# Attention of a fused transformer kernel: maxima and projections laid out by phases of one group and one query half

### What is the reference?

```python
q = (x @ Wq.T).reshape(b, t, 8, 32)
kv_latent = x @ Wkv_down.T
k = (kv_latent @ Wk_up.T).reshape(b, t, 8, 32)
v = (kv_latent @ Wv_up.T).reshape(b, t, 8, 32)
scores = jnp.einsum('bqhd,bkhd->bhqk', q, k) * 32 ** -0.5
attn = jax.nn.softmax(scores, axis=-1)
out = jnp.einsum('bhqk,bkhd->bqhd', attn, v).reshape(b, t, 256)
return out @ Wo.T
```

### What does the change do?

A phase is now one group and one query half, 8 units; there are eight. The maxima of a phase are 16 tiles instead of a group's 32. Only the first phase's are scanned ahead of the units; those of each next phase run beside the units of the phase before, 5, 5, 5, 5, 5, 4, 3 and 0 halves in its eight units, and their transpose to rows is in its last unit. The 16 projection steps of the second batch are spread over units 0 to 23, one or two a unit, and the output projection of batch 0 is in unit 39. Halves, rows, steps and output projection share one ring of three banks in program order. qst is laid out by query half. The reciprocals are cut in six parts in every phase, and the next FFN's first steps begin at unit 4 of group 3 instead of unit 1 and end at its unit 15 instead of 10.

```diff
-        TILES = HG * KT
+        TILES = HG * TT
...
-        qst = [sb(f"qst{g}", [P, HG, T], F32R) for g in range(NG)]
+        qst = [sb(f"qst{g}", [P, QC, HG, CH], F32R) for g in range(NG)]
...
-        BESIDE_LAST = {1: ("stats0",), 2: ("norm0",), 3: ("tr0", "xh0", "xl0"), 4: ("router0", "lg0"),
-                       5: ("stats1", "lt0", "sg0"), 6: ("rank0", "order0", "norm1"), 7: ("pair0",),
-                       8: ("comb0", "parts0", "ct0", "ce0"), 9: ("tr1", "xh1", "xl1"),
-                       10: ("router1", "lg1")}
+        BESIDE_LAST = {4: ("stats0",), 7: ("norm0",), 8: ("tr0", "xh0", "xl0"), 9: ("router0", "lg0", "stats1"),
+                       10: ("lt0", "sg0"), 11: ("rank0", "order0", "norm1"), 12: ("pair0",),
+                       13: ("comb0", "parts0", "ct0", "ce0"), 14: ("tr1", "xh1", "xl1"), 15: ("router1", "lg1")}
...
         UN = QC * KT
         STEPS = 16
         HALVES = 2 * TILES
-        PAIRS = NB * NG * UN // 2
-        MAX_FROM = {0: 0, 1: 2, 2: 4}
-        MAX_RATE = {0: 5, 1: 5, 2: 6}
-        MAX_OUT = {G: n + -(-HALVES // MAX_RATE[G]) for G, n in MAX_FROM.items()}
-        PROJECT_FROM = MAX_OUT[0]
-
-
-        HALF_SLOTS = (0, 1, 2, 3, 4, 5)
-        STEP_SLOTS = ((0, 0), (0, 1), (1, 2), (2, 3), (3, 4), (4, 6))
+        UNITS = NB * NG * UN
+        PHASES = UNITS // KT
+        PAIRS = UNITS // 2
         SC_BANKS = 3
         MAX_BANKS = (6, 7, 3)
-        PROJ_UNIT = 3
-
-        def beside(G, n):
-
-            halves = steps = ()
-            if G in MAX_FROM and MAX_FROM[G] <= n < MAX_OUT[G]:
-                i = MAX_RATE[G] * (n - MAX_FROM[G])
-                halves = tuple(range(i, min(i + MAX_RATE[G], HALVES)))
-            if G == 0 and n >= PROJECT_FROM:
-                i = 6 * (n - PROJECT_FROM)
-                steps = tuple(range(i, min(i + 6, STEPS)))
-            return halves, steps
+        HALF_RATE = (5, 5, 5, 5, 5, 4, 3, 0)
+        STEP_RATE = (1, 1, 0, 0, 1, 1, 1, 2, 1, 0, 0, 0, 1, 1, 1, 1, 0, 0, 0, 0, 1, 1, 1, 1)
+        OUT_UNIT = NG * UN + KT - 1
+
+        def items_of(at):
+
+            p, r = divmod(at, KT)
+            items = []
+            if p + 1 < PHASES:
+                first = sum(HALF_RATE[:r])
+                items += [("half", p + 1, first + k) for k in range(HALF_RATE[r])]
+                if r == KT - 1:
+                    items.append(("rows", p + 1, 0))
+            if at < len(STEP_RATE):
+                first = sum(STEP_RATE[:at])
+                items += [("step", 1, first + k) for k in range(STEP_RATE[at])]
+            if at == OUT_UNIT:
+                items += [("out", 0, 0), ("out", 0, 1)]
+            return items
+
+        ITEMS = [item for at in range(UNITS) for item in items_of(at)]
+        BANK_OF = {item: MAX_BANKS[k % 3] for k, item in enumerate(ITEMS)}
+        ITEM_SLOTS = ((0, 1), (1, 2), (2, 4), (4, 9))
...
+        def maxima_before(p):
+
+            return TILES + (p - 1) * HALVES if p else 0
...
-                    if b or g:
-
-                        sp.wait_ge(A1.mxr, maxima_before(NG * b + g))
+                    if g and b == 0:
+
+                        sp.wait_ge(A1.mxr, TILES - TT + 1)
                     if b:
 
                         sp.wait_ge(A1.ex, HG * UN * (NG * (b - 1) + g + 1))
...
-                if pair == PAIRS - 8:
+                if pair == PAIRS - 6:
                     pow_ln(F1B, 0)
-                if pair == PAIRS - 6:
+                if pair == PAIRS - 4:
                     pow_ln(F1B, 1)
...
             def project_step(b, m):
 
                 bank = project_bank(b, m)
-                if m >= project_banks(b):
-
-                    left = m - project_banks(b)
-                    if left < 2:
-                        pe.wait_ge(A1.xl, 2 * b + left + 1)
-                    elif left < 12:
-                        pe.wait_ge(A1.lo, 10 * b + left - 1)
-                    else:
-                        pe.wait_ge(A1.hi, 14 * b + left - 1)
+                if b == 0 and m >= 8:
+                    step_read(b, m - 8)
+                if b and m == 4:
+
+                    for j in range(HG):
+                        pe.wait_ge(A1.stg[j], 16 * 6 * 2)
                 kind, i = divmod(m - 4, 4)
                 g, h = divmod(i, 2)
                 o = ps[:, bank, :]
-                if b and m == 0:
-                    pe.wait_ge(A1.mte, 2)
...
             def max_tile(i):
 
-                j, qt = divmod(TILES - 1 - i, KT)
-                if qt == KT - 1:
+                j, qt = divmod(TILES - 1 - i, TT)
+                if qt == TT - 1:
                     pe.wait_ge(A1.stg[j], 16 * 6)
                 if i >= 4:
                     pe.wait_ge(A1.mxr, i - 3)
                 for half in range(2):
-                    last = mm(ps[:, 2 * (i % 4) + half, :], qst[0][0:KROWS, j, qt * P:(qt + 1) * P],
+                    last = mm(ps[:, 2 * (i % 4) + half, :], qst[0][0:KROWS, 0, j, qt * P:(qt + 1) * P],
                               kst[0][0:KROWS, j, half * CH:(half + 1) * CH], start=True, stop=True)
                 last.then_inc(A1.mxp, 1)
...
-            def max_half(G, i):
-
+            def bank_read(item):
+
+                k = ITEMS.index(item)
+                if k < 3:
+                    pe.wait_ge(A1.mte, 1)
+                    return
+                kind, a, i = ITEMS[k - 3]
+                if kind == "half":
+                    pe.wait_ge(A1.mxr, maxima_before(a) + i + 1)
+                elif kind == "rows":
+                    pe.wait_ge(A1.mte, a + 1)
+                elif kind == "step":
+                    step_read(a, i)
+                else:
+                    pe.wait_ge(A1.xu, i + 1)
+
+            def max_half(p, i):
+
+                G, qc = divmod(p, QC)
                 g, half = G % NG, i % 2
-                j, qt = divmod(TILES - 1 - i // 2, KT)
-                if qt == KT - 1 and half == 0:
+                j, k = divmod(TILES - 1 - i // 2, TT)
+                if qc == 0 and k == TT - 1 and half == 0:
                     pe.wait_ge(A1.stg[j], 16 * 6 * (G + 1))
-                if i == 0:
-                    pe.wait_ge(A1.mte, G)
-                if i >= 3:
-                    pe.wait_ge(A1.mxr, maxima_before(G) + i - 2)
-                mm(ps[:, MAX_BANKS[i % 3], :], qst[g][0:KROWS, j, qt * P:(qt + 1) * P],
+                mm(ps[:, BANK_OF["half", p, i], :], qst[g][0:KROWS, qc, j, k * P:(k + 1) * P],
                    kst[g][0:KROWS, j, half * CH:(half + 1) * CH], start=True, stop=True).then_inc(A1.mxp, 1)
 
-            def max_out(G):
-                pe.wait_ge(A1.m2, G + 1)
-                nc.tensor.transpose(ps[0:2 * TILES, 6, 0:P], m2[:, :], ident[:]).then_inc(A1.mt, 1)
+            def max_rows(p, bank):
+                pe.wait_ge(A1.m2, p + 1)
+                nc.tensor.transpose(ps[0:2 * TILES, bank, 0:P], m2[:, :], ident[:]).then_inc(A1.mt, 1)
+
+            def out_half(h, bank):
+                pe.wait_ge(A1.ao, 2 * NG)
+                ao = seq[:, 0:2 * T].rearrange("p (g t) -> p g t", g=NG)
+                for t in range(TT):
+                    c = slice((h * TT + t) * P, (h * TT + t + 1) * P)
+                    for g in range(NG):
+                        last = mm(ps[:, bank, t * P:(t + 1) * P], ao[:, g, c], a1o[:, g, :], start=(g == 0), stop=(g == NG - 1))
+                last.then_inc(A1.pj, 1)
+
+            def beside_scores(item):
+
+                bank_read(item)
+                kind, a, i = item
+                if kind == "half":
+                    max_half(a, i)
+                elif kind == "rows":
+                    max_rows(a, BANK_OF[item])
+                elif kind == "step":
+                    project_step(a, i)
+                else:
+                    out_half(i, BANK_OF[item])
...
             def attend(G):
-                pe.wait_ge(A1.mrow, 16 * MROWS * (G + 1))
                 for n in range(UN):
-
-                    halves, steps = beside(G, n)
                     at = G * UN + n
-
-                    def between(k):
-                        if k in HALF_SLOTS and HALF_SLOTS.index(k) < len(halves):
-                            max_half(G + 1, halves[HALF_SLOTS.index(k)])
-                        for m in steps[slice(*STEP_SLOTS[k])]:
-                            project_step(1, m)
-
-                    for j in range(3):
+                    if n % KT == 0:
+                        pe.wait_ge(A1.mrow, 16 * MROW_DMAS * (at // KT + 1))
+                    items = items_of(at)
+                    for j in range(HG):
                         scores(G, n, j)
-                        if j == 1 and n == MAX_OUT.get(G):
-                            max_out(G + 1)
-                        between(j)
+                        for item in items[slice(*ITEM_SLOTS[j])]:
+                            beside_scores(item)
                         if j == 1 and at % 2 and at > 1:
                             prob_sums(at // 2 - 1)
```

(158 more changed lines are left out.)

### Where does the old version spend its time?

How to read it: one execution, slowest core, us unless ns; L and a number is a source line. 1 busy time by engine, 2 the same in 40 slices (tenths; PEclk the granted TensorE clock), 3 DMA queues, 4 the chain that set the end, 5 groups by cost and what they waited for, 6 DMA issues and landing times.

```text
span 884.5 us, 11581 instructions
## 1 busy us (share of the span) xinstructions
PE 761.7 (86%) x3400; PEld 465.0 (53%) x3435; DVE 581.5 (66%) x1482; ACT 539.8 (61%) x939; POOL 527.4 (60%) x461
## 2 busy tenths in 40 slices
PE   3899998544999999989779599899989988788897
PEld 2677776433777776666553244444425433226665
DVE  5647458899745647666779688648846874617763
ACT  2888886502888887666464355575563546664665
POOL 4789897312788868766730055446654546565656
PEclk9899999865999999999985599999999998899999
DMA  9100020000000000000051230042041012000000
GB/s 229 32 1 0 1 119 1 0 0 0 1 1 0 1 0 1 1 0 1 0 114 30 60 85 1 2 98 46 1 107 39 1 36 85 1 1 1 13 13 24
DMA packets 18426, 25.35 MB, mean 29 GB/s; under 512 B 5660, under 2 KB 14280, under 8 KB 18120
## 3 DMA queue, kind: packets, MB, share of 16 engines
q1 hardware_dynamic: 17208, 24.60, 10.9%
q10 hardware_dynamic: 1136, 0.14, 0.1%
q0 software_dynamic: 32, 0.00, 0.0%
HBM read 8.35 MB, written 3.67 MB: 14 GB/s over the span
## 4 chain that ended last, share of the span: by engine, by line
PE 52%; DVE 29%; ACT 6%; issue 6%; POOL 4%; DMA 2%; SPq 1%; DVEq 0%; ACTq 0%; POOLq 0%; another core or an unknown queue 0%
PE ps L1048 6%; PE ps L744 5%; PE ps L1060 5%; PE ps L745 5%; PE ps L746 5%; PE ps L1033 4%; DVE work L1849 4%; PE ps L833 4%; PE ps L836 4%; PE ps L834 4%; DVE mc L1855 3%; PE ps L1070 3%; DVE hb L1671 3%; DVE xn L1507 2%; DVE v_sb L1762 2%
## 5 line engine op out<-in xcount | busy, mean ns | idle before, releaser
L661 POOL TENSOR_TENSOR qst<-hb,qst 128x512 fp32r<-128x512 f32 x144 | 187.4, 1306 | 65.1 <-ACT qst L1216 62.6
L1378 ACT ACTIVATE hb<-ps 128x512 f32<-128x512 f32 x256 | 141.4, 597 | 97.6 <-PE ps L1048 88.0
L1216 ACT ACTIVATE qst<-hb 128x512 fp32r<-128x512 f32 x240 | 151.0, 629 | 62.2 <-DVE hb L1671 61.2
L1671 DVE TENSOR_TENSOR hb<-hb,ps 128x512 f32<-128x512 f32 x192 | 130.2, 685 | 74.5 <-ACT hb L1207 34.3
L727 POOL TENSOR_TENSOR acc<-hb 128x512 f32<-128x512 f32 x65 | 82.4, 1287 | 133.1 <-ACT hb L1378 133.1
L661 POOL TENSOR_TENSOR kst<-hb,qst 128x512 fp32r<-128x512 f32 x96 | 124.6, 1307 | 46.8 <-ACT qst L1216 46.5
L1855 DVE TENSOR_REDUCE mc<-ps 128x1 f32<-128x512 f32 x192 | 119.9, 678 | 27.5 <-PE ps L1033 27.4
L1207 ACT ACTIVATE hb<-ps,b1T 128x512 f32<-128x512 f32 x160 | 109.7, 687 | 23.3 <-PE ps L746 22.8
L1048 PE MATMUL ps<-qst,kst 98*128 98x512 f32 x256 | 108.8, 458 | 9.6 <-ACT hb L1378 4.4
L1048 PEld LDWEIGHTS ps<-qst,kst 98*128 98x128 f32 x256 | 47.9, 199 | 97.0 <-ACT hb L1378 62.5
L834 PE MATMUL ps<-qst,kst 128*128 128x512 f32 x240 | 94.4, 393 | 0.0
(11 more groups left out here) (296 smaller groups left out, 1466.7 us busy)
## 6 DMA issues: line engine op xcount, KB each, us to landing
qst<-qk SPq DMA_DIRECT2D x48, 128.0 KB, 2.5
kst<-qk SPq DMA_DIRECT2D x48, 128.0 KB, 2.5
ffn_split<-qst SPq DMA_DIRECT2D x1, 1920.0 KB, 6.0
qst<-ffn_split SPq DMA_DIRECT2D x1, 1920.0 KB, 7.2
x<-in_L_attn_x_dram SPq DMA_DIRECT2D x2, 512.0 KB, 6.4
hb<-in_L_ffn_w_dram SPq DMA_DIRECT2D x1, 1024.0 KB, 9.0
out_dram<-x SPq DMA_DIRECT2D x4, 256.0 KB, 2.3
ffn_split<-kst SPq DMA_DIRECT2D x1, 640.0 KB, 9.1
```

The costliest lines, as they stand in the source:

```text
L661: nc.gpsimd.tensor_tensor(hidden_lo[u % SLOTS], hslot(S, u, True), hidden_hi[u % SLOTS].bitcast(F32), ALU.subtract).then_inc(hid_lo, 1)
L1216: A(hidden_hi[u % SLOTS], hslot(S, u, True), ACT.Copy).then_inc(hid_hi, 1)
L1378: A(probs_of(G * UN + n)[:, j, :], ps[:, at % SC_BANKS, :], ACT.Exp, scale=HD ** -0.5).then_inc(A1.ex, 1)
L1671: V.tensor_tensor(hslot(S, u, True), hslot(S, u, False), ps[:, G_BANKS[f.gate(u) % 2], :], ALU.mult).then_inc(S.gated, 1)
```

### How fast was the old version?

| before | |
|---|---|
| time, median of 3 runs | 883.88 us (883.57 to 886.4) |
| the profiled execution | 886.27 us, span 884.5 us, mean granted clock 0.928 |
| busy, share of the span | PE 86%, DVE 66%, ACT 61%, POOL 60% |
| scans of the first maxima (DVE alone) | from about 457 to 501 us |
| first score matmul / last sums of attention | 506.2 us / about 793 us |
| stretch 520 to 532 us | PE busy 12.00 of 12, DVE 8.92, clock 1.00 |
| stretch 556 to 568 us (hand-over of group 1's maxima) | PE 8.25, DVE 7.12, clock 0.86 |
| stretch 640 to 652 us (hand-over of group 2's) | PE 8.86, DVE 7.96, clock 0.86 |
| stretch 736 to 748 us (in group 3) | PE 9.90, DVE 8.35, clock 0.72 |
| stretch 748 to 760 us (in group 3) | PE 9.83, DVE 7.42, clock 0.86 |

### Did it help?

Faster: a run takes 3.2% less time than it did.

| | before | after |
|---|---|---|
| time, median | 885.14 us (883.57 to 886.74, 4 runs) | 856.72 us (853.34 to 859.05, 4 runs) |
| the profiled execution's span | 884.5 us | 851.6 us |
| mean granted clock | 0.928 | 0.946 |

The ratio of the times is 0.9683, with a 95% interval of 0.9666 to 0.970: 28 us faster. The two profiled executions stand 32.9 us apart, because that of after is the fastest of its four and that of before one of the slower ones. What follows compares these two traces, and judges the experiments by medians.

The account below looks back on a forecast made before the run. Two engines were taken to bound the attention stage: VectorE in the serial scans before the first unit, then TensorE in the units. The terms -21 + 7 + 25 - 13 = -2 us gave 882 us, range 868 to 896.

Parts of the forecast that it names:

- 16 scans fewer: Before the attention's first unit: 16 of VectorE's 32 serial scans go, 1.32 us each, all on the path, 21 us saved.
- 32 halves more beside the units, 0.21 us each: In the attention units, paced by TensorE: maxima rise from 3 x 64 to 7 x 32 = 224 halves, +7 us.
- hand-overs: Maxima handed over in each phase's last unit: +22 us for four new ones, +3 for three old ones.
- last group, projections, six-half units: Attention relief: 9 us from the last group's later, spread FFN reading, 4 from the second batch's projections and six-half units.
- the price of a half: In the attention units: each half of maxima adds 0.21 us to a unit of 2.97 us.
- the price of a hand-over: At a phase's end: 4.5 us of stall plus some 1 us at the lower clock, 5.5 for each new one.
- the exposed DMA of the rows: At a phase's end: the first score had waited 3.79 us for it; remaining scores and sums hide perhaps 2.8.
- the relief: In the last group, about 69 us for units worth 48: FFN reading begins later, over twelve units, 9 us back.
- The range's lower end: Whole kernel: 868 us, the fast end of the range around the predicted 882 us; chance of being faster 0.44.

### Why was the prediction wrong?

The forecast was 882 us, with 868 to 896 as the range; the kernel took 856.7, against 885.1 before. The main cause of the 28 us has two parts. Sixteen serial scans went from the path: with them put back alone the kernel took 877.4 us, 20.6 more. And the hand-over of the maxima (VectorE's small chain, transpose, copy, two DMAs into the rows) costs 0.6 and 0.7 us in the two phases where it can be read, instead of 4.9, although there are seven beside the units instead of three: with the same halves only placed late in each phase (2, 5, 5, 5, 5, 5, 5, 0 instead of 5, 5, 5, 5, 5, 4, 3, 0) the kernel took 870.2 us, 13.5 more.

Term by term, predicted and then found in the traces:

| term | predicted | found |
|---|---|---|
| 16 scans fewer | -21 us | -22.7 us to the first score; 20.6 when put back |
| 32 halves more beside the units, 0.21 us each | +7 | +7, by phases that match that price |
| hand-overs | +25 | about -12.5 |
| last group, projections, six-half units | -13 | about -4.5 |
| sum | -2 | -33 between the traces (-28.4 by medians) |

From the first score to the output projection of the last group, where the attention ends, passed 293.0 us before and 282.6 after, and with the 22.7 us of the scans that is the whole difference between the traces. The found figure of the hand-overs is an estimate: seven at 0.6 us, 4.2, against 4.9 and 6.9 us in the two phases of the kernel before where one can be parted from the rest (34.84 us where 29.9 are expected from 29 halves, 37.82 where 30.9 are from 34), and 4.9 taken for the first one, 16.7 in all. The 6.9 may also hold what VectorE lost in units with six halves. The row on the last group is what is left of the sum.

- **Right: the scans.** That they were wholly on the path, at 1.32 us each, held within 2 us.
- **Right: the price of a half.** A pair of units with five halves each took 8.02 us before and 8.04 after. A phase with 35 halves and no hand-over took 31.10 us, where 8 x 2.97 + 35 x 0.21 gives 31.1.
- **Wrong, the step that failed: the price of a hand-over.** The prediction took the stop seen before, 3.1 us, as the hand-over's own length, added an exposed DMA of the rows and the lower clock, and charged 5.5 us for each of the new ones and 1 us more for the old. But only about 1 us of that stop was the chain's own work. Its cast and copy took 1.15 and 1.19 us because GpSimd's adds of 1.25 us held them. This could be read ahead of time in the timeline before: ahead of the first unit, with no add of GpSimd beside them, the same cast and copy of 128x32 took 0.18 us each. Taking the cast and the copy of the kernel before past GpSimd, by another kind of operation (a maximum over an axis of length 1), gave 8.3 us with nothing else changed.
- **Missed with it: what the taper does.** Four halves and then three in the last loaded units let VectorE reach the chain sooner. It ended 0.06 us before GpSimd's next add started, and the stop was 0.79 us. With five halves in the last loaded unit it came 0.08 us too late, the cast took 1.21 us, and the stop was 2.44 us. With the halves placed so, a hand-over cost 6.4 and 3.8 us in the two phases where the changed kernel's costs 0.6 and 0.7: the 5.5 us charged were a fair price for a badly placed hand-over, and the order of the halves is what makes it cheap. The change puts more hand-overs on the path and makes each one cheap; the prediction saw only the first.
- **Missed: the short stops by themselves leave the clock alone.** After stops of 2.44 us the granted clock stood at 0.50 for several microseconds. After three of the four stops of 0.8 us it stayed at 1.00; after the other TensorE stopped again 0.5 us of work later, for 1.38 us, and the clock fell to 0.50. With the stops of the late placing filled by matmuls whose results are not used, and nothing sooner ready, the kernel took 863.9 us instead of 870.2. The Trainium skill, TensorE: Matmul & The Clock Gate, § Part 1: The HAM clock gate, gives its clock gate two levels, 1.2 and 2.4 GHz, set by how busy the engine was recently; the 0.50 and 1.00 here agree.
- **Wrong: the exposed DMA of the rows.** The prediction counted about 1 us of it as a stop in each new hand-over. In the fourth hand-over 3.1 us passed from the transpose to the next phase's first score (617.18 to 620.29), and TensorE had scores and sums of the unit for all of it.
- **Wrong in size: the relief.** The FFN's first steps, placed later, were to give 9 us back in the last group. From the end of the last group's first unit to the end of the attention (729.58 to 799.1 us before, 692.79 to 766.0 after) passed 73.2 us instead of 69.5, with 27 more halves that explain 5.7: 2.0 us of relief, or 2.6 if 0.6 is taken off for the hand-over that now lies in it. The other 4 us, for projections and units with six halves, are the rest of that row, some 2 us, and no run parts them. Nearly all of the FFN's routing now lies in eight units without maxima, where TensorE waits 4.7 us for one of VectorE's results and the clock is 0.90.
- The range's lower end stood on a hand-over being dear in any place. No case was priced in which its cost fell, and that is the case which came.

### What carries over to other kernels?

A stop seen in a trace is not the length of the work that ends it: look at the durations of the small operations in that chain beside the same kind elsewhere, and at what GpSimd does in the same microsecond. When such a chain must move, give the engine that runs it less work just ahead, so that it ends before GpSimd starts. Here it did so by 0.06 us, a margin that the prediction did not count on. And count the price of a stop with the clock that falls behind it: a stop made shorter can be worth more than its own time.

### What did the runs show of the hardware that was not expected?

- A cast or a copy of 128x32 or 128x16 elements on VectorE took 1.15 to 1.21 us beside a GpSimd add of 1.25 us and ended with it, against 0.17 to 0.18 us otherwise. A subtraction with two SBUF inputs behaved alike (0.84 to 0.90 us against 0.17). A maximum over an axis of length 1, from and to SBUF, took 0.17 to 0.19 us right beside the same adds, and can stand in for a copy.
- Stops of TensorE of 1.84, 2.15, 2.44 and 3.15 us were followed by a granted clock of 0.50; stops of 0.79 and, with matmuls ahead of them, of 0.53 and 0.90 us were not. A stop of 0.80 us with one of 1.38 us after 0.5 us of work was; one of 1.38 us alone was not. Eight unused matmuls for each of four late hand-overs gave 6.3 us; ten for each of three in the kernel before gave 4.0.
